# The order of loads and stores on the SyncE queue in two stages of an attention and FP4 MLP layer

**Trace summary.** One profiled execution on the slowest core, in us unless ns is written; L12 is line 12 of the kernel. 1 busy time (PEld: TensorE's weight loads), 2 busy tenths in 40 slices (PEclk: granted clock), 3 DMA queues, 4 the chain that ended last, 5 costly groups with the idle time before them and its releaser, 6 DMA issues.

```text
span 7811.6 us, 60364 instructions; the slowest of 8 cores (7714.8 to 7811.6 us)
## 1 busy us (share of the span) xinstructions
PE 2735.6 (35%) x11098; PEld 1140.0 (15%) x11098; DVE 4016.5 (51%) x9696; ACT 2063.0 (26%) x4067; POOL 3.2 (0%) x13
## 2 busy tenths in 40 slices
PE   1165456441332134730033333332222222222278
PEld 0022122210110011310011111111111111111133
DVE  0401310236667765158744444446777777777712
ACT  0233233222222222222122222222333333333311
POOL 0000000000000000000000000000000000000000
PEclk9987778765665566765565566666555555555589
DMA  7500110022001100001211111112111111111065
GB/s 92 135 22 17 46 36 22 30 57 54 33 33 38 38 33 33 22 24 45 58 49 55 47 56 47 56 48 67 38 38 38 38 38 38 38 38 38 29 181 187
DMA packets 227713, 396.20 MB, mean 51 GB/s; under 512 B 147861, under 2 KB 147989, under 8 KB 217626
## 3 DMA queue, kind: packets, MB, share of 16 engines
q1 hardware_dynamic: 226778, 375.57, 14.8%
q0 software_dynamic: 576, 16.78, 1.9%
HBM read 246.44 MB, written 145.33 MB: 50 GB/s over the span
## 4 chain that ended last, share of the span: by engine, by line
PE 29%; issue 24%; DVE 21%; ACT 11%; DMA 9%; SPq 5%; DVEq 1%; ACTq 0%
PE gps L1054 5%; PE ups L1110 5%; PE kvg_ps L394 4%; DMA xa<-x 4%; PE c1ps L910 3%; PE d_ps L1208 3%; PE c2ps L933 2%; SPq L195 2%; DMA xqu<-xqT_h 2%; PE q_ps L443 2%; PE prA L588 1%; DVE gld L1122 1%; DMA winw<-L_ffn_w_up 1%; PE xp4t L1142 1%; ACT hqf L1148 1%
## 5 line engine op out<-in xcount | busy, mean ns | idle before, releaser
L1142 PE MATMUL xp4t<-ident_b,hq 128*128 128x128 bf16 x704 | 178.9, 261 | 1365.7 <-ACT hqf L1148 1317.7
L1033 PE MATMUL xp3t<-ident_b,xq 128*128 128x128 bf16 x256 | 67.8, 265 | 1392.3 <-DVE xq L728 1363.1
L1110 PE MATMUL ups<-wquT,xqu 128*128 128x512 bf16 (+1 forms) x1536 | 375.1, 412 | 224.3 <-DMA xqu<-xqT_h 189.8
L1016 DVE TENSOR_SCALAR xn<-xa,rstd_all,mrs_all 128x1024 f32<-128x1024 f32 x32 | 26.0, 812 | 777.2 <-DMA xa<-x 777.2
L1054 PE MATMUL gps<-wqgT,xqf 128*128 128x512 bf16 (+1 forms) x1536 | 392.7, 427 | 19.4 <-ACT xqf L1040 19.4
L363 DVE SCALAR_TENSOR_TENSOR xn<-xn,rstd_all,rep_s 128x1024 bf16<-128x1024 f32 x32 | 41.1, 1284 | 691.7 <-ACT xn L352 691.7
L890 PE MATMUL xp2t<-ident_b,xn 128*128 128x128 bf16 x256 | 64.8, 265 | 934.5 <-DVE xn L878 431.2
L1122 DVE TENSOR_TENSOR gld<-gld,up 128x2816 f32<-128x2816 f32 x32 | 98.9, 3092 | 537.4 <-ACT up L1119 537.4
L689 ACT ACTIVATE qb_sgn<-qb_u 128x704 f32<-128x704 f32 x128 | 101.1, 790 | 897.6 <-DVE qb_u L682 896.8
L1208 PE MATMUL d_ps<-wqdT,hln 128*128 128x512 bf16 x1408 | 313.4, 384 | 69.1 <-DMA hln<-hqT_h 59.6
L394 PE MATMUL kvg_ps<-qkvT,fmsup 128*128 128x512 bf16 x1024 | 310.2, 473 | 23.1 <-ACT fmsup L378 23.1
(11 more groups left out here) (243 smaller groups left out, 6988.1 us busy)
## 6 DMA issues: line engine op xcount, KB each, us to landing
xa<-x SPq DMA_DIRECT2D x160, 512.0 KB, 4.0
gate_h<-gate SPq DMA_DIRECT2D x32, 1408.0 KB, 5.7
gld<-gate_h SPq DMA_DIRECT2D x32, 1408.0 KB, 6.9
hqT_h<-hqf SPq DMA_DIRECT2D x32, 704.0 KB, 3.7
hln<-hqT_h SPq DMA_DIRECT2D x32, 704.0 KB, 5.2
out<-otl SPq DMA_DIRECT2D x32, 512.0 KB, 3.0
winw<-L_ffn_w_gate SPq DMA_DIRECT2D x22, 512.0 KB, 3.6
winw<-L_ffn_w_up SPq DMA_DIRECT2D x22, 512.0 KB, 3.5
```

The source lines that it names most:

```text
L1110: S.add("pe", lambda pe, b=b, ic=ic, cgo=cgo, cgw=cgw, cgi=cgi: pe.matmul(u_ps[cgi % 4][:, 0:cgw], xqu[b][:, P * ic:P * (ic + 1)], wquT[:, ...
L1142: S.add("pe", lambda pe, b=b, ic=ic: pe.transpose(xp4_ps[ic % 2], hq[b][:, P * ic:P * (ic + 1)], ident_b[:]), waits=tw, inc="PE", ev="a2_t ...
```

**Starting point.**

| what | before |
|---|---|
| measured time | 7838.37 us, median of 2 runs (7829.05 to 7847.69) |
| profiled execution | 7813.23 us, span of its slowest core 7811.6 us |
| spans of the 8 cores | 7714.8 to 7811.6 us |
| busy: TensorE, VectorE, ScalarE | 35%, 51%, 26% of the span |
| 1900 to 2900 us (MLP with weight quantization) | VectorE busy 698.00 us of 1000 |
| 4100 to 5600 us (most of the gate stage, start of the up stage) | TensorE 466.29, VectorE 746.49, ScalarE 372.88 us of 1500 |
| SyncE waiting for ScalarE's xqf / gate | 951.8 us / 403.8 us, 32 times each |

**Task.**

```python
x = L0_attn_x                                   # (16, 2048, 1024) f32
xn = _layernorm(x, axis=-1)
s = _L0_attn_ref(xn, ...)     # linear attention, x2 = xn + gamma*attn, then
                              # hdd = gelu(rmsnorm(x2) @ conv1_w.T + conv1_b)
                              # s = x2 + gamma * (hdd @ conv2_w.T + conv2_b)
# FP4 branch: every operand is quantized in blocks of 16 and multiplied
def fp4_linear(x, w):
    xq = fp4_quant_dequant(x)
    wq = fp4_quant_dequant(w)
    return jnp.einsum('bsk,nk->bsn', xq, wq)
gate = fp4_linear(xn, w_gate)                   # 1024 -> 2816
y = fp4_linear(xn, w_up)
h = jax.nn.silu(gate) * y
g = _silu(fp4_linear(h, w_down))                # 2816 -> 1024
return x + s * g
```

**Patch.** The store of `s_t` moves from the end of its tile to the start of the next tile's second half, behind that tile's slice of weight quantization. In the gate stage both stores of a tile move behind the load of the next tile.

```diff
@@ MLP stage, second half @@
                 for tt in range(4):
                     t = 4 * sp + tt
                     b4 = t % 4
                     b2 = t % 2
+                    if t >= 1:
+                        S.add("sy", lambda sy, t=t: sy.dma_start(
+                            out=g["s_h"][P * (t - 1):P * t, :], in_=s_t[(t - 1) % 2][:]),
+                            waits=["p2_s%d" % (t - 1)], inc="SS%d" % ((t - 1) % 2),
+                            ev="p2_sst%d" % (t - 1))
                     for hh in range(2):
...
-                    S.add("sy", lambda sy, t=t, b2=b2: sy.dma_start(
-                        out=g["s_h"][P * t:P * (t + 1), :], in_=s_t[b2][:]),
-                        waits=["p2_s%d" % t], inc="SS%d" % b2, ev="p2_sst%d" % t)
                     pump(25)
+            S.add("sy", lambda sy: sy.dma_start(
+                out=g["s_h"][P * 31:P * 32, :], in_=s_t[31 % 2][:]),
+                waits=["p2_s31"], inc="SS%d" % (31 % 2), ev="p2_sst31")
             pump(10 ** 9)
@@ gate stage @@
+            def a1_stores(t):
+                S.add("sy", lambda sy, t=t: sy.dma_start(
+                    out=g["xqT_h"][P * t:P * (t + 1), :], in_=xqf[t % 2][:]),
+                    waits=["a1_fme%d_7" % t], inc="SQ%d" % (t % 2), ev="a1_xqst%d" % t)
+                S.add("sy", lambda sy, t=t: sy.dma_start(
+                    out=g["gate_h"][P * t:P * (t + 1), :], in_=gate_t[t % 2][:]),
+                    waits=["a1_sil%d_5" % t], inc="SG%d" % (t % 2), ev="a1_gst%d" % t)
+
             for t in range(NT):
...
                     out=xa[b][:], in_=g["x"][P * t:P * (t + 1), :]),
                     waits=ldw, inc="XA%d" % b, ev="a1_x%d" % t)
+                if t >= 1:
+                    a1_stores(t - 1)
...
-                S.add("sy", lambda sy, t=t, b=b: sy.dma_start(
-                    out=g["xqT_h"][P * t:P * (t + 1), :], in_=xqf[b][:]),
-                    waits=["a1_fme%d_7" % t], inc="SQ%d" % b, ev="a1_xqst%d" % t)
...
-                S.add("sy", lambda sy, t=t, b=b: sy.dma_start(
-                    out=g["gate_h"][P * t:P * (t + 1), :], in_=gate_t[b][:]),
-                    waits=["a1_sil%d_5" % t], inc="SG%d" % b, ev="a1_gst%d" % t)
+            a1_stores(NT - 1)
```

**Effect.** New time over old: 0.9274, so faster.

| what | before | after |
|---|---|---|
| measured time, median | 7817.64 us (10 runs, 7765.35 to 7847.69) | 7310.95 us (13 runs, 7215.5 to 7352.98) |
| ratio after / before | | 0.9274, 95% interval 0.9232 to 0.9317 |
| profiled execution, span of core 0 | 7811.6 us | 7213.4 us |
| same, core 4 | 7730.0 us | 7160.0 us |

By the ratio the change gives 7.26% of 7818, or 568 us. Against that stand 598 us on core 0 and 570 us on core 4 in the profiled executions.

What follows compares the result with a forecast made beforehand. The prediction took the gate stage's serial chain per tile, with x loaded behind the gate store, as the bound: 7838 - 536 is 7302 us, MLP stage 0, with a little from the clock 7285 us, range 7210 to 7370.

Steps and rivals of the forecast that it cites:

- x would land a tile early: Gate stage: the load of tile t+1, queued ahead of tile t's stores, brings x one tile before its use.
- The period: Gate stage: time from tile to tile falls from 43.7 to 26.4 us, 17.3 less on each of 31 tiles.
- sign passes behind the last silu: Gate stage, first term of the new period: four pairs of ScalarE sign passes of about 1.25 us, 5.0 us.
- VectorE's tail, transposes and copies: Gate stage, second term: VectorE from the step after the s5+s6 addition through transposes to first gate matmul, 8.8 us.
- first gate matmul to last silu: Gate stage, last term of the new period: from the tile's first gate matmul to its last silu, 12.6 us.
- The limit: Gate stage: VectorE runs ahead only to the step before the s5+s6 addition, since sign passes follow tile t's last silu.
- a clock that stays higher: Gate stage: PE idles some 10 us instead of 28 between tiles; a higher clock may save 1 or 2 us a tile.
- The MLP stage, given 0 within 20 us: MLP stage: the delayed s store lands under VectorE's existing 4.28 us weight-load wait; 0, within 20 us either way.
- The prediction's rival: Gate x load or VectorE stays held to the last silu, late s stores cost 2 us on 31 tiles: 7900 us; slower 0.01.

**Why the prediction was right, and where it was off.**

**The main cause.** Before the change, the load of the next x stood in SyncE's list behind the store of `gate`, which waits for the last silu of the tile. So VectorE could not start the next tile until 7.2 us after that silu, and its work and that of TensorE and ScalarE on the matmuls and silus followed one another, 43.7 us a tile. With the load ahead of the stores VectorE runs 14 us of the next tile's work under this tile's transposes and matmuls, and the tiles stand 25.2 us apart: 31 x 18.5 = 574 us on core 0, 559 us on core 4. With the gate stage part alone the kernel took 0.929 of the time before, the whole gain; with the MLP part alone 0.9974, with an interval that holds 1. That it is the overlap and not only the load is shown by holding VectorE back until the last silu with the load still early: 36.1 us a tile, ratio 0.969, so 7.6 us a tile are the load's and 10.9 the overlap's. The Trainium skill says, in "DMA: Bandwidth & Descriptors", section "Anatomy of one DMA — SWDGE (gpsimd) path", that DMA engines do not wait on semaphores and that a semaphore wait happens on the issuing sequencer before dispatch. That section tells of DMAs issued by GpSimd; the traces agree for those of SyncE here: before the change the load was issued only 0.5 us after the last silu (4629.35 to 4629.82), just behind the gate store, while the DMA engines were 14% busy in that stage; SyncE's wait for ScalarE's `xqf` fell from 951.8 to 398.7 us on core 0 with the order of its list alone.

**How early x is.** The prediction said that x would land a tile early. It is indeed asked for a tile earlier than before. But each load after the first two still goes behind a last silu, that of two tiles back, is issued 8.6 us ahead of its own xn (4229.10 to 4237.72), and lands 6.8 us after its issue in the median, 7.2 at most. VectorE never waits for it after the first tile, but with 1.5 to 2 us to spare and not a tile's time.

**The period, 26.4 us predicted, 25.2 measured.** The prediction added it up from three terms. In one tile of the trace after: sign passes behind the last silu, predicted 5.0 us, measured 4.3 (4228.62 to 4232.89); VectorE's tail, transposes and copies, predicted 8.8, measured 8.8 (4232.89 to 4241.68); first gate matmul to last silu, predicted 12.6, measured 11.4 there (4241.68 to 4253.07), 11.9 in the tile before and 12.8 in the one after. With 25.2 us on average, the last term averages 12.1, so 0.7 us of the 1.2 too many lie in the first term and 0.5 in the last. The first term was too large because the step after the addition needs only the first half's last sign pass, not both halves'. The limit was named as the trace shows it: VectorE stops at the step that adds two of the sign results and waits there for ScalarE 31 times, 167.9 us in all, because the sign passes stand behind the last silu in ScalarE's list.

**TensorE's clock.** I gave 1 or 2 us a tile to a clock that stays higher when TensorE idles 10 us instead of 28. The mean granted clock over the gate stage rose from 0.61 to 0.71, but that is mostly a matter of shares: the tiles read have the same two levels in both kernels, 0.50 in the first matmuls of a tile (before 4616.79 to 4620.16, after 4216.68 to 4220.05) and 1.00 in the later ones (before 4622 to 4628, after 4245 to 4252), and what fell away is idle time at a low clock (0.55 from 4629.5 to 4656 before). The idle before the transposes is 9.9 us now, and the first silu still starts 3.7 us after the first gate matmul in two of the three tiles read (4216.68 to 4220.41, 4266.12 to 4269.85), as it did before the change (4616.79 to 4620.52), and 3.3 us after it in the third. So in these two tiles the eight matmuls ahead of it still run at about 0.43 us each (the spacing of the weight loads there in both traces) at a granted clock of 0.50, the 1.2 GHz level. TensorE's busy time in the stage, for the same 1792 matmuls and transposes, fell from 460 to 445 us, 0.5 us a tile: a smaller term than I gave.

**The MLP stage, given 0 within 20 us.** It held as far as the runs can tell: with this part alone the kernel took 20 us less by the ratio, whose interval, 0.9934 to 1.0014, goes from 52 us less to 11 more. The store of `s_t`, now behind a weight store and a weight load, takes 3.2 us instead of 2.0 (core 4), and the following addition waited for it once, 2.2 us (core 0); in VectorE's list the slice that waits 4.6 us for that weight load stands ahead of the addition. I didn't see the one small gain: the load of the next group's first attention result (x2) no longer stands behind the last s store of this group. VectorE's wait for it was 15 us shorter on core 4 (129.7 to 114.8 us), and the stage 5 to 10 us shorter on the three cores compared.

**A difference that was not the change's.** On core 0 the MLP stage was 59 us shorter in the profile after. With the MLP stage in its old form and the gate part changed it was 51 us shorter too (1570.7 for 1621.4 us), so nearly all of it is the difference between two executions: the mean TensorE matmul there took 265 ns in the profile before (610.2 us for 2304) and 239 ns in that one (539.1 us for the 2260 recorded), for the same matmuls and transposes, at a mean granted clock of 0.62 and 0.65.

**The sum.** 536 us were predicted for the gate stage, 559 to 574 came; the time was put at 7285 us, the median is 7311 us, and the ratio gives 7250 us (0.9274 x 7818). The prediction's rival, that something else still tied the load or VectorE to the last silu, at 7900 us, did not come about. With VectorE alone tied to it and the load free, the kernel took 7611 us.

**What to carry to other kernels.**

An engine's list is executed in order, and a store that waits for the end of a tile holds back every load behind it: put the next tile's load ahead of the stores. The later in the tile the thing that the store waits for, the more it brings: here 15.3 of the 18.5 us a tile came with the store that waits for the last silu, 3.2 with the one that waits for the transposes' copies. Check too how long before its use the load then goes: here it was 8.6 us for a load that takes 6.8. Cost such a change as a new period, from the chain that is left, and not by the wait that vanishes: here the load's own wait was 7 us a tile and the gain 18.5, because VectorE began to overlap with TensorE and ScalarE. Then look for the next in-order list that stops the overlap; here it is ScalarE's, whose sign passes stand behind the tile's silus. No run moved them, so what that would bring is open.

**What the runs showed of the hardware that was not expected.**

The load of one x tile (512 KB) took 6.7 us from its issue to its use when it followed the 1408 KB gate store by 0.4 us, but 4.3 and 4.0 us (4207.69 to 4211.94, 4235.69 to 4239.67) when it followed the 256 KB xqf store. By the landings of all 32 loads on core 0, it is 6.6 us in the median in the kernel before, and this in the kernel that moves the gate store alone:
```profile
L1022 SPq DMA_DIRECT2D xa<-x x32: 332/386/847, 3812.2 to 4690.8; - x32
...
DMA to landing us min/median/max: 3.6/4.2/5.0
```
So about 2.5 of the 7.2 us between the last silu and xn went with the large store just ahead of the load, a cost of the order by itself. The same shows on a small scale in the 256 KB store of `s_t`, 2.0 us in its old place and 3.2 us in its new one, often right behind a 512 KB weight load. That the two transfers share the DMA engines is the likely reason; no run here tested it alone.
